# Graph attention on eight cores: early steps in halves, more and smaller chunks, x loaded later

## The edit

The steps 0 to 23 make their masks and weights in two halves of 512 queries, where only steps 0 and 1 did. The chunks become 8, 8, 8, 12, 12, 16 blocks (six instead of five). Pieces of x are asked for later in most cases, and each is scored after the step before whose block it was asked for. The exponents of each chunk come after the last step of the chunk before. GpSimd adds piece by piece into an accumulator of half the size. Seven warming products stand at the start instead of five.

```diff
-CHUNKS = [T, 8, 12, 20, 16]
+CHUNKS = [T, 8, 8, 12, 12, 16]
...
-X_PIECES += [(2, 4 * k, 4 * k + 4, (8, 10, 11)[k]) for k in range(3)]
-X_PIECES += [(3, 4 * k, 4 * k + 4, (15, 17, 18, 20, 21)[k]) for k in range(5)]
-X_PIECES += [(4, 4 * k, 4 * k + 4, (34, 36, 38, 40)[k]) for k in range(4)]
+X_PIECES += [(2, 0, 4, 11), (2, 4, 8, 13)]
+X_PIECES += [(3, 4 * k, 4 * k + 4, (17, 20, 21)[k]) for k in range(3)]
+X_PIECES += [(4, 4 * k, 4 * k + 4, (28, 31, 33)[k]) for k in range(3)]
+X_PIECES += [(5, 4 * k, 4 * k + 4, (40, 42, 44, 45)[k]) for k in range(4)]
...
-HALVED = [0, 1]
+
+HALVED = list(range(24))
...
-WARM = (5, 2, 4)
+WARM = (7, 2, 4)
...
-SCORE_AFTER = {4: [2], 5: [3], 8: [4], 10: [5], 11: [6], 16: [7], 18: [8], 19: [9], 21: [10], 22: [11],
-               36: [12], 38: [13], 40: [14], 42: [15]}
-ARGS_AFTER = {6: 1, 14: 2, 25: 3, 45: 4}
-X_MEAN_AFTER = 50
-BASE_AFTER = 53
+SCORE_AFTER = {piece[3]: [k] for k, piece in enumerate(X_PIECES) if piece[0] > 0}
+ARGS_AFTER = {7: 1, 15: 2, 23: 3, 35: 4, 47: 5}
+
+SUM_AFTER = {1: 6, 2: 8, 3: 9, 4: 12, 5: 14, 6: 18, 7: 22, 8: 24, 9: 29, 10: 32, 11: 34, 12: 41, 13: 43, 14: 46, 15: 48}
+X_MEAN_AFTER = 51
+BASE_AFTER = 54
...
-SUM_AFTER = {1: 12, 2: 23, 3: 26, 4: 28, 5: 30, 6: 43, 7: 46}
-
-SPREAD_AFTER = {5: 1, 12: 2, 23: 3, 43: 4}
+SPREAD_AFTER = {5: 1, 13: 2, 21: 3, 33: 4, 45: 5}
...
-        x_acc = sb("x_acc", [P, T, D])
+        x_acc = sb("x_acc", [P, 4, D])
...
+            for k in range(1, len(X_PIECES)):
+                if k == 1:
+                    pool.wait_ge(s_x[0], 16)
+                pool.wait_ge(s_x[k], 16)
                 if k >= 2:
                     pool.wait_ge(s_xa, k - 1)
 
                 pool.wait_ge(s_wts, SUM_AFTER[k] + 1)
...
+                nc.gpsimd.tensor_tensor(x_acc[:, :, :], rows_of(0) if k == 1 else x_acc[:, :, :], rows_of(k),
+                                        ALU.add).then_inc(s_xa, 1)
```

More of the change, by code:

```diff
@@ L155, in build @@
         acc_set = [acc_a if (NC - 1 - c) % 2 == 0 else acc_b for c in range(NC)]
[L157 to L162, removed]
+        k_key_ps = acc_set[0][:, 0, 0:D]
+        k_qry_ps = acc_set[0][:, 1, 0:P]
+        warm_ps = acc_set[0][:, 2, 0:P]
+        xt_ps = [acc_set[1][:, half, :] for half in range(2)]
+        spread_ps = [acc_set[1][:, 2, 0:P]] + [acc_set[c][:, 2, 0:P] for c in range(1, NC)]
         x_mean_ps = acc_a[:, 2, 0:D]
@@ L208, in build @@
         s_z = sem("blocks_of_z_ready")
-        s_xa = sem("eighths_of_x_summed")
+        s_xa = sem("additions_of_x_pieces")
         s_mask_half = sem("first_halves_of_masks_ready")
@@ L285, in _, with rows_of @@
             nc.gpsimd.memset(eps[:, :], EPS).then_inc(s_const, 1)
[L287 to L291, removed]
+            def rows_of(k):
+                c, lo, hi, _ = X_PIECES[k]
+                return x_all[:, START[c] + lo:START[c] + hi, :]
+            for k in range(1, len(X_PIECES)):
+                if k == 1:
+                    pool.wait_ge(s_x[0], 16)
+                pool.wait_ge(s_x[k], 16)
                 if k >= 2:
@@ L295, in _ @@
                 pool.wait_ge(s_wts, SUM_AFTER[k] + 1)
[L296 to L299, removed]
+                nc.gpsimd.tensor_tensor(x_acc[:, :, :], rows_of(0) if k == 1 else x_acc[:, :, :], rows_of(k),
+                                        ALU.add).then_inc(s_xa, 1)
+            pool.wait_ge(s_xa, len(X_PIECES) - 1)
             after(nc.gpsimd.tensor_tensor(x_acc[:, 0:2, :], x_acc[:, 0:2, :], x_acc[:, 2:4, :], ALU.add))
```

## The program it belongs to

```
Wh = x @ W                                    # x 8192x128 f32, W 128x128
s_key, s_qry = Wh @ a[:128], Wh @ a[128:]
e = leaky_relu(s_qry[:, None] + s_key[None, :], 0.2)
attention = softmax(where(adj > 0, e, -1e9), axis=1)   # adj 8192x8192 int32
x = layernorm(x + elu(attention @ Wh))
```

## The kernel as it stood

| | before |
|---|---|
| median of 2 runs | 149.51 us (149.11 to 149.91) |
| the profiled execution's own time, its span | 148.43 us, 146.6 us |
| PE, DVE, ACT, POOL busy | 132.7, 118.9, 98.8, 20.0 us |
| transfers | 38.61 MB, mean 263 GB/s |
| chain that ended last | DMA 60%, DVE 16%, issue 7%, ACT 6% |
| mask of 128x1024, L320 | 1057 ns, 64 with the halved, 66.5 us |
| weights of 128x1024, L465 | 1281 ns (5 to 60 us) |
| weights of 128x512, L465 | 746 ns (5 to 60 us) |
| merge, L490 | two operations of about 0.7 us |
| score of one block, L441 | 286 ns, one every 0.216 us |

### Profiler output for the unedited kernel

One profiled execution on the slowest core, in us unless ns is written; L12 is line 12 of the kernel. 1 busy time (PEld: TensorE's weight loads), 2 busy tenths in 40 slices (PEclk: granted clock), 3 DMA queues, 4 the chain that ended last, 5 costly groups with the idle time before them and its releaser, 6 DMA issues.

```text
span 146.6 us, 3079 instructions; the slowest of 8 cores (145.8 to 146.6 us)
## 1 busy us (share of the span) xinstructions
PE 132.7 (91%) x1098; PEld 127.6 (87%) x1098; DVE 118.9 (81%) x296; ACT 98.8 (67%) x177; POOL 20.0 (14%) x19
## 2 busy tenths in 40 slices
PE   7979999998999969999999999999999999996630
PEld 6949988997998959899999999999999899995620
DVE  0689698879787989987785799998879999966582
ACT  3278578578766559796766667889999875422562
POOL 2000000001400000667500000067600000000000
PEclk9999999999999999999999999999999999999996
DMA  4899999999999999999999999999999992000112
GB/s 153 170 311 314 332 312 324 328 347 309 334 316 295 288 299 333 359 325 316 329 317 333 341 297 312 318 301 340 343 328 313 329 322 104 0 0 0 36 40 72
DMA packets 12543, 38.61 MB, mean 263 GB/s; under 512 B 1392, under 2 KB 2288, under 8 KB 12528
## 3 DMA queue, kind: packets, MB, share of 16 engines
q1 hardware_dynamic: 12384, 38.15, 81.2%
q10 hardware_dynamic: 144, 0.26, 0.5%
HBM read 37.88 MB, written 0.52 MB: 262 GB/s over the span
## 4 chain that ended last, share of the span: by engine, by line
DMA 60%; DVE 16%; issue 7%; ACT 6%; SPq 5%; PE 3%; DVEq 0%; ACTq 0%
DMA adj<-adjT 60%; DVE wts L473 9%; SPq L262 3%; ACT mask L320 2%; PE acc_b L675 2%; SPq L249 2%; ACT z_all L337 1%; DVE stats L593 1%; DVE z_all L541 1%; DVE x_all L569 1%; DVE z_all L555 1%; ACT ln_var L389 1%; DVE x_all L586 1%; PE acc_a L744 1%; ACT x_all L373 1%
## 5 line engine op out<-in xcount | busy, mean ns | idle before, releaser
L320 ACT ACTIVATE mask<-adj 128x1024 bf16<-128x1024 int32 (+1 forms) x64 | 66.5, 1040 | 27.8 <-DMA adj<-adjT 27.3
L465 DVE SCALAR_TENSOR_TENSOR wts<-r_ps,u,mask 128x1024 f32<-128x1024 f32 (+1 forms) x50 | 61.2, 1238 | 11.9 <-ACT mask L320 9.9
L675 PE MATMUL acc_b<-z_all,wts 128*128 128x129 f32 x576 | 67.3, 276 | 0.9 <-DVE wts L465 0.6
L675 PEld LDWEIGHTS acc_b<-z_all,wts 128*128 128x128 f32 x576 | 65.6, 192 | 1.9 <-issue 1.7
L675 PE MATMUL acc_a<-z_all,wts 128*128 128x129 f32 x448 | 53.8, 277 | 3.5 <-DVE wts L465 2.8
L675 PEld LDWEIGHTS acc_a<-z_all,wts 128*128 128x128 f32 x448 | 51.4, 192 | 5.6 <-issue 5.6
L337 ACT ACTIVATE z_all<-x_all,z_all 128x128 f32<-128x128 f32 x64 | 24.0, 387 | 0.0
L473 DVE SCALAR_TENSOR_TENSOR wts<-r_ps,u,mask 128x512 f32<-128x512 f32 x32 | 21.7, 744 | 2.3 <-ACT mask L320 2.1
L296 POOL TENSOR_TENSOR x_acc<-x_acc,x_all 128x1024 f32<-128x1024 f32 x6 | 14.2, 2370 | 49.6 <-DVE wts L465 49.6
L441 DVE SCALAR_TENSOR_TENSOR dot<-x_all,k_key 128x128 f32<-128x128 f32 x64 | 14.6, 286 | 0.0
L296 POOL TENSOR_TENSOR x_acc<-x_all 128x1024 f32<-128x1024 f32 x1 | 2.4, 2433 | 34.3 <-DVE wts L465 34.3
(11 more groups left out here) (68 smaller groups left out, 56.3 us busy)
## 6 DMA issues: line engine op xcount, KB each, us to landing
adj<-adjT SPq DMA_DIRECT2D x64, 512.0 KB, 18.0
x_all<-x SPq DMA_DIRECT2D x15, 256.0 KB, 16.8
out<-x_all SPq DMA_DIRECT2D x3, 128.0 KB, 2.0
x_all<-x ACTq DMA_DIRECT2D x1, 256.0 KB, 2.8
out<-x_all SPq DMA_DIRECT2D x2, 64.0 KB, 1.8
wa_t<-WTa SPq DMA_DIRECT2D x1, 65.0 KB, 2.6
w_in<-W SPq DMA_DIRECT2D x1, 64.0 KB, 18.4
```

The source lines that it names most:

```text
L320: return nc.scalar.activation(mask[:, i % MASK_SLOTS, lo:hi], adj[:, i % ADJ_SLOTS, lo:hi], ACT.Relu, scale=OPEN)
L465: return nc.vector.scalar_tensor_tensor(out=wts[:, i % W_SLOTS, lo:hi], in0=r[:, lo:hi], scalar=u[:, i:i + 1], in1=mask[:, i % MASK_SLOTS, ...
L675: return nc.tensor.matmul(acc(c, t), lhs, z_all[:, j, :], start=j == START[c] and place(c, t)[2] == 0, stop=j == END[c] - 1, skip_group_ch ...
```

## Forecast, written ahead of the run

Transfers were taken to set the pace, then VectorE (DVE) from 107.54 us on. From 149.5 us, minus 0.8 of surviving early gain, plus 1.2 for later masks, it summed to 149.9 us, range 147.3 to 151.8 us.

## Measured

The edit cost 1.2% of the run time.

The changed kernel is slower: 150.54 us (median of 12 runs, 150.04 to 152.33) against 148.95 us (11 runs, 148.19 to 149.91) for the kernel before, a ratio of 1.012 with a 95% interval of 1.0085 to 1.0154. By the ratio that is about 1.8 us, by the two medians 1.6 us; the ratio leaves out one slow execution of the changed kernel, that of 152.33 us. The profiled execution took 151.83 us; its slowest core, core 2, has a span of 150.0 us, the others 147.4 to 148.6. Before, the spans were 145.8 to 146.6.

A forecast was written before the change was run, and what follows sets the result against it.

The forecast's parts named there:

- Masks 48 to 51 come 1 to 2 us later, of which waits take up part: ScalarE after step 47: late exponents delay these masks; waits of 0.67, 0.38 and 1.07 us absorb part, net plus 1.2 us.
- The 0.6 us of exponentials: ScalarE, last chunk's border: exponentials to be made after the late exponents and before a mask of 1.05 us.
- An earlier PE is mostly given back: Steps 0 to 23: blocks land up to 2.4 us earlier, but PE's lead is lost behind DVE from 107.54 us; 0.8 us survives.
- the other half of the prediction's argument: By step 46 the same bytes are asked for, so the last long transfer still lands at 103.95 us.
- The extra work of VectorE: Halves cost 0.21 us in each of 22 steps, 4.6 us, plus a 1.4 us merge; both fall where DVE waited for masks.
- The one merge more: VectorE, from one merge more: 1.4 us, falling where DVE waited for masks.
- The warming products: Kernel start: two more warming products cost up to 0.5 us, which is taken up.
- The other side: Late exponents cost nothing and PE's early stalls go, DVE keeping up with three us: 146.5 us; faster by over 2%, chance 0.09.
- As many in 40:60: PE's stalls in 40 to 60 us, put at 23 matmuls as in 20 to 40 us, 2.5 us each.

The follow-up runs named there:

- the last border mended: Changed kernel with the last chunk's spread and exponents back after steps 43 and 45, its four x pieces asked for and scored earlier: 147.68 us, ratio 1.0032 to the kernel before.

## Looking back

### Why the prediction was right, and where its terms were off

The forecast was 149.9 us from 149.5, a little slower, in the range 147.3 to 151.8, with 0.83 on a change within 2%. The measured loss is 1.2%, about 1.8 us where 0.4 was summed. The direction held, and so did the mechanism at the last chunk's border, in front of step 48. Two terms of the sum were off: an early gain of 0.8 us that was to survive did not, and the later masks cost 1.5 us where 1.2 was put. About half of the range lay below the 149.5 us it started from, so that the measured time fell into it says little by itself.

**The main cause is the place of the last chunk's exponents.** VectorE makes them after step 47 instead of 45, and ScalarE must turn them into exponentials before it makes mask 48. ScalarE stood idle for them for 1.87 us on core 0, mask 48 (that of step 48) moved from 99.85 to 102.38 us, mask 51 from 105.91 to 107.93, and the core's span from 146.2 to 148.0. With the exponents put back after step 45 (and the last four pieces of x and their scores one or two steps earlier), the rest of the change kept, the time was 1.0032 times the kernel before instead of 1.012. With the late exponents kept, but masks 48 and 49 made ahead of ScalarE's wait for them, it was 1.0048 times, beside 1.0122 for the changed kernel on the same chip: over half of the loss is idle time of ScalarE with masks waiting behind it. With the late exponents alone put into the kernel before it was 1.023 times, a loss of 3.4 us, of which 1.07 us on core 0 are not the place of the exponents but an addition of GpSimd that held one of VectorE's small operations.

**"Masks 48 to 51 come 1 to 2 us later, of which waits take up part", net 1.2 us: right in kind, a little too small.** From mask 47 to mask 48 it took 1.66 us before and 3.60 after (medians of the eight cores; 1.59 and 3.52 on core 0), so the border alone cost 1.9 us. Mask 48 of core 0 came 2.53 us later only because mask 47 was 0.60 us late already. Small waits of ScalarE for landings between masks 48 and 51 took up a part of it, 0.5 us on core 0. From mask 47 to mask 51 it was 7.64 us before and 9.14 after, 1.5 us more. The waits of VectorE for masks took up nothing behind mask 51, since ScalarE itself has no gap between mask 48 and mask 56. The last weights kept a distance of 15.64 us from mask 51 in both kernels, so what is lost at mask 51 is lost at the end: 2.0 us on core 0, 1.8 us of span. The 0.6 us of exponentials were a sum of three durations that overlap; from the first one's start to the next mask it was 0.33 us.

**"An earlier PE is mostly given back", with 0.8 us surviving: nothing survives.** The lead was there. Core 0's mask 20 began at 46.80 us instead of 48.92, and not through the halves: of three kernels run beside each other it was at 45.58 us with the later x and whole masks, at 46.02 with the later x and halves, and at 49.20 with neither. But at the border at step 24, where ScalarE must wait for exponents too, it is lost. ScalarE after, core 0, around mask 24:

```profile
53.29 1.15 ACT L323 ACTIVATE mask<-adj 128x512 bf16<-128x512 int32 x2 [0.21 <-DMA adj<-adjT]
54.34 0.39 ACT L340 ACTIVATE z_all<-x_all,z_all 128x128 f32<-128x128 f32 x1
57.46 0.21 ACT L329 ACTIVATE u<-u_arg 128x12 f32<-128x12 f32 x1 [2.73 <-DVE b_arg L462]
...
57.77 1.04 ACT L323 ACTIVATE mask<-adj 128x1024 bf16<-128x1024 int32 x1
```

Mask 23 is 1.45 us ahead of the kernel before (54.74), mask 24 is 1.06 us behind (56.71; at the median of the eight cores 0.46 us, 57.21 against 56.75). The prediction looked for this stall at the last border only. And yet the earlier stalls cost next to nothing: with the last chunk's exponents alone put back after step 45 they were as long as in the changed kernel, 8.1 us in sum, and 0.9 of the 1.2% were gone. Behind step 24 ScalarE waits for landings again, and mask 47 began at 98.40 us before and at 98.59 after (medians of the eight cores; 98.26 and 98.86 on core 0). So the other half of the prediction's argument was right: the same bytes are asked for by step 46 and set the pace, and the lead ends there. What was wrong is that it kept 0.8 us of it in the sum. Of two kernels run beside each other, one with the new x, chunks and halves and one without, mask 47 began at 97.10 and at 96.98 us (medians again), so there too the lead was gone.

**The extra work of VectorE: off the path, as far as the runs can tell.** Without the halves the ratio was 1.0086 (1.0042 to 1.0129) instead of 1.012, so taking 4.6 us of work off VectorE gave 0.3% or 0.4%, within the uncertainty of both. The one merge more was not taken out alone. **The warming products: right.** After seven of them PE of core 0 still waited 0.77 us for the load of W and a.

**The other side**, that the late exponents cost nothing and PE's early stalls go, fell on its first half, and the second gave little: on core 0 PE did 180 matmuls instead of 175 in 20:40, and 160 instead of 161 in 40:60. It also took PE's stalls too large. "As many in 40:60" as the 23 matmuls of 20:40 were 30 (151 against 181), and both are those of core 6; on core 0 PE did 175 matmuls in 20:40, 6 fewer than in 60:80. What stays open is the last 0.3% with the last border mended. There PE was the later one at the end, by 0.5 us at the median of the eight cores (VectorE's first operation behind the weights waited 1.80 us for it instead of 1.31); which of PE's gaps between 40 and 100 us makes that was not tried.

### What to carry to other kernels

An engine takes its work in order, so a wait placed early in its list holds all that stands behind it, also work whose inputs are there: here ScalarE stood idle for 1.87 us with the next masks behind it. When a producer's step is moved later, look at what stands behind the consumer's wait and how much slack that engine has from there to the end, rather than at the wait itself. A lead won where transfers set the pace is worth nothing unless the bytes that the later steps wait for come earlier too. And a small VectorE job that is moved should be looked at again for its length: moved beside an addition of GpSimd, an operation of 0.2 us took 1.2 to 1.3 us here.

### What the runs showed of the hardware

With the late exponents alone in the kernel before, VectorE operations of 0.23 us on 128x16 elements took up to 1.31 us, beside an addition of GpSimd: on core 0, u_arg ran from 100.88 to 102.18 us, the addition of 128x512 elements from 100.88 to 102.15. The four operations together were 0.9 to 1.5 us longer on the eight cores, and mask 48, which waited for the result, carried it to the end. The Trainium skill, page "SBUF — State Buffer", section "Who interferes with whom", says that VectorE and GpSimd share a pair of ports, that operations such as tensor_scalar can take it under some conditions, and that whoever comes first has it for its whole instruction. These rows agree with that: u_arg ended 0.03 us after the addition. In the kernel with the exponents of all borders made earlier, a tensor_tensor of one element per partition took 1.22 us instead of 0.16 in the same way, from 76.91 to 78.13 us beside an addition from 76.85 to 78.12.

The tail of VectorE is rigid: in eight traces of seven different kernels the last five weights began 15.64 to 15.66 us after mask 51 on every core, whatever the chunks, the halves and the chip. One row therefore stands for the end of VectorE's chain; TensorE's last products came up to 0.5 us later behind it in two of the kernels.
